# A mask product on GpSimd that waits for VectorE's low part of x, in a graph-network kernel on one core

## The chip, the cores and the metric

One core of a Trainium2 chip runs the whole program. The metric is device microseconds of one execution; the time before is the median of three timed runs. One further execution was profiled. Engines are named as the profile names them: PE (TensorE; PEld is its weight load), DVE (VectorE), ACT (ScalarE), POOL (GpSimd), SP (the engine that issues nearly all DMAs).

## What is computed

64 graphs of 128 nodes with 256 features, `x` [64, 128, 256], an adjacency matrix `adj` [64, 128, 128] and a node mask. Two residual blocks, each with a layer norm behind it:

```python
# block 1
q, k = split(x @ Wqk); v = x @ Wv
agg = einsum('bij,bjd->bid', adj, k * mask)
w = mask / sqrt(256) * sum(q * agg, -1)
x = layernorm(x + softmax(w, axis=1)[..., None] * v)
# block 2: two hypergraph convolutions, H = (adj != 0)
h = relu(Dn * H @ (Be * H.T @ (x @ W1.T)) + b1)
h = layer_norm(h, gamma, beta)
y = Dn * H @ (Be * H.T @ (h @ W2.T)) + b2
x = layernorm(x + (y + x))
```

`Dn` and `Be` are inverses of the weighted degrees and of the column counts of H.

## The kernel before

The 64 graphs are worked on in 16 groups of four (GR = 4). Every engine has its program written out by hand, in order, with semaphores between the engines. The body is a `step(g, n, m, ...)`, in which three groups are in flight: group g is in block 2, group n = g + 1 in block 1, and group m = g + 2 is being loaded and prepared. There are 14 steps that have an m (groups 2 to 15) and one more without. Most inputs have two buffers, chosen by `par`, the parity of the group. A product in full precision is made of three matmuls from a high and a low part of each operand (`split_product`, L263), so ACT writes a rounded high part and DVE the rest, the low part.

What happens to x of group m, near the end of a step:
- ACT: `xt_high` (L481) writes `xt_hi` once PE has done the v product of group n.
- DVE: `x1_aggregate` (L674, L677) writes `ve1`, `g_scale` (L630) writes `gp`, `x1_bias` (L681) writes `nmr1`, `xt_low` (L601) writes `xt_lo` of group m from the two SBUF tiles `xt_in` and `xt_hi`, `square_sums` (L704) reduces a PSUM tile to `ssq`. The next step begins with `hidden_stats` (L711 `hmu`, L714, L717 `hve`), the incidence `ht` (L609), `u_rows` (L725 `u`), `zt_low` (L687) and `dots` (L636), which reads `am`.
- POOL: `x1_rstd` (L920) writes `rstd1`, then `masked_adj` (L915) writes `am`, the product of `a_in` and `mask_in`, 128x512 from SBUF. The next step begins on POOL with `hidden_rstd` (L943, `rs`), and `r_scale` (L908, L909).
- PE: w2_product of group g, q_transposes (L387), and then the next step: t_product (which needs `xt_lo`), z_product (L357), s_product (L315), c2_product (L409, which needs `u`), w1_product and so on. w_transpose (L321) needs `w_col` from `dots`.
- ACT: `x1_apply` (L514) needs `nmr1`; after it `u_copy` of the last two rows (L522), which `hidden_stats` needs; then `t_copy` (L485).
- SP: stores and reloads `dn` through DRAM (L211, L214), then loads the transposed adjacency (L181), the adjacency and the mask (L185, L187; `masked_adj` waits for both, and each load of a buffer waits for the `am` made from its old content), x (L191) and, in the next step, xt (L177).

`am` has one buffer; `masked_adj` also waits for `w_ready`, that is for the `dots` of the group before.

Of the kernel before, what the change touches and what calls it, by code (L numbers as in the profile page):

```python
# [25 lines left out]
def wait(eng, sem, value):  # L26

    if isinstance(value, int) and value <= 0:
        return
    eng.wait_ge(sem, value)  # L30


def build_program(nc, xr, xt_dram, adj, adj_t, nodemask, mask_rows, wqk_t, wv, w1_t, w2_t, vecs, b2, out):
# [12 lines left out]
    with ExitStack() as ctx:  # L46
# [844 lines left out]
        def _(pool):  # L891
# [20 lines left out]
            def masked_adj(m):  # L912
                pool.wait_ge(am_loaded[m.par], 16 * AM_LOADS * (m.half + 1))
                wait(pool, s["w_ready"], m.n)
                Q.tensor_tensor(am[:], a_in[:, m.par], mask_in[:, m.par], ALU.mult).then_inc(s["am_ready"], 1)  # L915

            def x1_rstd(n):
# [36 lines left out]
            def step(g, n, m, last, late=False):  # L954
                if last:
                    hidden_rstd(last)
                    pool.wait_ge(s["u_ready"], last.n * GR + GR)
                r_scale(n)
                base_rows(g)
                square_pair(g, 0)  # L960
                if last and not late:
                    final_rstd(last)
                square_pair(g, 1)
                square_blocks(g)
                x1_rstd(n)
                if late:
                    final_rstd(last)
                if m:
                    masked_adj(m)

            setup()
            first = Group(0, 0)
            r_scale(first)
            masked_adj(first)
            pool.wait_ge(s["wv_hi_ready"], 1)
            Q.tensor_tensor(wv_lo[:], wv_raw, wv_hi[:].bitcast(F32), ALU.subtract).then_inc(s["wv_lo_ready"], 1)
            masked_adj(Group(0, 1))
            pool.wait_ge(s["b2_loaded"], 16)
            Q.tensor_scalar(b2_half[:], b2_rows[:], 0.5, 1.0, ALU.mult, ALU.mult).then_inc(s["b2_ready"], 1)
# [66 lines left out]
```

## Time and profile before

| | us |
|---|---|
| timed runs | 416.91, 417.88, 418.67 |
| median | 417.88 |
| profiled execution, its own time | 415.76 |
| its span, first to last instruction | 414.0 |
| PE busy | 400.1 (97% of the span) |
| DVE busy | 327.9 (79%) |
| ACT busy | 258.2 (62%) |
| POOL busy | 207.7 (50%) |

The span leaves 1.76 us of the profiled execution's time outside. PE's mean granted clock was 0.995 of full speed. Shares are averages over the whole span; what a wait costs is read where it stands in a step.

### The profile page before, as it was taken

How to read it: one execution, taken by the hardware profiler on the slowest of the kernel's cores; microseconds unless marked ns; L12 is line 12 of the kernel's file. 1: busy time of each engine (PE TensorE's matmuls, PEld its weight loads, DVE VectorE, ACT ScalarE, POOL GpSimd, SP SyncE). 2: the span in 40 equal slices, each digit the busy share in tenths (PEclk: the TensorE clock that was granted, in tenths of full speed). 3: DMA queues.
4: the chain of work that ended last, by engine and by line, in shares of the span. 5: the costliest groups of instructions: out<-in, count | busy, mean ns of one | idle time of the engine just before them, and what ended most of it. 6: DMA issues, size and time to landing. Idle time of an engine off the chain costs nothing. (4 is left out here: it accounts for less than half of the span.)

```text
span 414.0 us, 7788 instructions
## 1 busy us (share of the span) xinstructions
PE 400.1 (97%) x2648; PEld 360.4 (87%) x2648; DVE 327.9 (79%) x1082; ACT 258.2 (62%) x457; POOL 207.7 (50%) x174
## 2 busy tenths in 40 slices
PE   8999999999999999999999999999999999999893
PEld 7788989899898989889898998889899898989681
DVE  2576778797888879788787978879797887877775
ACT  3457465666857566674866668476576747655573
POOL 0565546464654646255454636446364564744242
PEclk9999999999999999999999999999999999999998
DMA  8822406142241615025161323416132151510002
GB/s 268 284 76 43 162 3 203 53 128 88 64 181 52 203 53 167 38 75 182 52 202 52 103 106 71 182 52 203 53 105 102 63 193 51 154 51 27 23 29 102
DMA packets 19487, 44.48 MB, mean 107 GB/s; under 512 B 4340, under 2 KB 4468, under 8 KB 19444
## 3 DMA queue, kind: packets, MB, share of 16 engines
q1 hardware_dynamic: 19160, 43.20, 32.1%
q10 hardware_dynamic: 288, 0.79, 0.5%
q8 instruction: 21, 0.34, 0.3%
q14 instruction: 18, 0.15, 0.1%
HBM read 35.56 MB, written 8.42 MB: 106 GB/s over the span
## 5 line engine op out<-in xcount | busy, mean ns | idle before, releaser
L263 PE MATMUL ps<-w_hi,h_lo 128*128 128x258 f32 x256 | 74.0, 289 | 0.0
L263 PE MATMUL ps<-w_hi,h_hi 128*128 128x258 f32 x256 | 73.0, 285 | 0.0
L263 PE MATMUL ps<-w_lo,h_hi 128*128 128x258 f32 x256 | 72.3, 282 | 0.0
L692 DVE TENSOR_TENSOR h_lo<-h,h_hi 128x512 fp32r<-128x512 f32 x64 | 56.9, 889 | 18.8 <-ACT h_hi L498 18.5
L495 ACT ACTIVATE h<-ps,vec_cols 128x512 f32<-128x512 f32 x64 | 43.5, 680 | 34.6 <-PE ps L263 33.6
L930 POOL TENSOR_TENSOR q<-sq 128x512 f32<-128x512 f32 x31 | 44.4, 1433 | 38.6 <-ACT sq L502 38.6
L925 POOL TENSOR_TENSOR base<-x,b_half 128x1024 f32<-128x1024 f32 x16 | 38.7, 2420 | 49.6 <-DVE f L735 48.7
L263 PE MATMUL ps<-zt_hi,w_lo 128*128 128x512 f32 x128 | 55.9, 437 | 0.0
L263 PE MATMUL ps<-zt_hi,w_hi 128*128 128x512 f32 x128 | 50.9, 398 | 0.0
L263 PE MATMUL ps<-zt_lo,w_hi 128*128 128x512 f32 x128 | 50.6, 395 | 0.0
L514 ACT ACTIVATE x<-r,nmr,rstd 128x256 f32<-128x256 f32 x64 | 33.3, 591 | 26.5 <-DVE nmr L681 26.5
L263 PEld LDWEIGHTS ps<-w_lo,h_hi 128*128 128x128 f32 x256 | 48.8, 191 | 0.0
L263 PEld LDWEIGHTS ps<-w_hi,h_hi 128*128 128x128 f32 x256 | 48.5, 189 | 0.0
L263 PEld LDWEIGHTS ps<-w_hi,h_lo 128*128 128x128 f32 x256 | 48.4, 189 | 0.0
L498 ACT CAST h_hi<-h 128x512 fp32r<-128x512 f32 x64 | 39.8, 621 | 2.0
L263 PE MATMUL ps<-wv_hi,xt_lo 128*128 128x256 f32 x128 | 37.2, 291 | 0.0
L522 ACT COPY u<-ps 128x258 f32<-128x258 f32 x64 | 22.1, 368 | 24.1 <-PE ps L263 24.0
L263 PE MATMUL ps<-wv_hi,xt_hi 128*128 128x256 f32 x128 | 35.5, 278 | 0.0
L263 PE MATMUL ps<-wv_lo,xt_hi 128*128 128x256 f32 x128 | 35.4, 277 | 0.0
L502 ACT ACTIVATE sq<-h 128x1024 f32<-128x1024 f32 x32 | 33.8, 1055 | 0.0
L951 POOL TENSOR_TENSOR rstd<-ve,neg_half 128x4 f32<-128x4 f32 (+1 forms) x17 | 20.8, 1224 | 25.6 <-issue 21.1
L357 PEld LDWEIGHTS ps<-gp,x 128*128 128x128 f32 x256 | 31.0, 192 | 2.9 <-issue 1.7
(108 smaller groups left out, 996.4 us busy)
## 6 DMA issues: line engine op xcount, KB each, us to landing
xt_in<-in_xt SPq DMA_DIRECT2D x16, 512.0 KB, 7.8
x_in<-in_x SPq DMA_DIRECT2D x16, 512.0 KB, 7.5
out_x<-y SPq DMA_DIRECT2D x15, 512.0 KB, 2.6
at_in<-in_adj_t SPq DMA_DIRECT2D x16, 256.0 KB, 5.6
a_in<-in_adj SPq DMA_DIRECT2D x16, 256.0 KB, 5.7
mask_in<-in_nodemask SPq DMA_DIRECT2D x16, 256.0 KB, 6.5
dn_rows<-dn_dram SPq DMA_DIRECT2D x16, 256.0 KB, 4.6
f<-in_w_t SPq DMA_DIRECT2D x2, 512.0 KB, 9.0
```

What stands on the lines that cost most here:

```text
L263: mm = nc.tensor.matmul(o, w[a], m[b], start=first and j == 0, stop=last and j == 2)
L357: mm = nc.tensor.matmul(ps_zt[:, c, k * N:(k + 1) * N], x1[:, g.par, k, c * P:(c + 1) * P], gp[:, g.par, k, :], start=True, stop=True)
L495: nc.scalar.activation(h[:, hc, :], ps[:, W1_BANK[hc], :], ACT.Relu, bias=vec_cols[:, hc:hc + 1]).then_inc(s["h_ready"], 1)
L498: nc.scalar.copy(h_hi[:, hc, :], h[:, hc, :]).then_inc(s["h_hi_ready"], 1)
L502: nc.scalar.activation(sq[:, 2 * half:2 * half + 2, :], h[:, 2 * half:2 * half + 2, :], ACT.Square).then_inc(s["sq_ready"], 1)
L514: nc.scalar.activation(x1[:, n.par, k, :], r1[:, k, :], ACT.Identity, bias=nmr1[:, k:k + 1], scale=rstd1[:, k:k + 1]).then_inc(s["x1_ready ...
L522: nc.scalar.copy(u0[:, k, :], ps[:, bank[k], 0:W2N]).then_inc(s["u0_ready"], 1)
L692: V.tensor_tensor(h_lo[:, hc, :], h[:, hc, :], h_hi[:, hc, :].bitcast(F32), ALU.subtract).then_inc(s["h_lo_ready"], 1)
L925: Q.tensor_tensor(base[:], x1[:, g.par], b2_half[:].unsqueeze(1).to_broadcast([P, GR, D]), ALU.add).then_inc(s["base_ready"], 1)
L930: Q.tensor_tensor(q1[:, half, :], sq[:, 2 * half, :], sq[:, 2 * half + 1, :], ALU.add).then_inc(s["q1_ready"], 1)
L951: Q.tensor_tensor(rstd2[:, part], ve2[:, part], neg_half[:, part], ALU.pow).then_inc(s["rstd2_ready"], len(ks))
```

## The change

In POOL's `masked_adj(m)` a third wait is added, for all groups but the first two: the product starts only when `xt_lo` of the same group m has been written. The count `m.n + 1` is right because `xt_lo_ready` is raised once per group, in order.

```diff
             def masked_adj(m):
                 pool.wait_ge(am_loaded[m.par], 16 * AM_LOADS * (m.half + 1))
                 wait(pool, s["w_ready"], m.n)
+                if m.n > 1:
+                    pool.wait_ge(s["xt_lo_ready"], m.n + 1)
                 Q.tensor_tensor(am[:], a_in[:, m.par], mask_in[:, m.par], ALU.mult).then_inc(s["am_ready"], 1)
```

## Rows read from the trace of the kernel before

**Rows 1.** The page: an engine's busy time, share of the span and instructions.

```profile
PE 400.1 (97%) x2648; PEld 360.4 (87%) x2648; DVE 327.9 (79%) x1082; ACT 258.2 (62%) x457; POOL 207.7 (50%) x174
```

**Rows 2.** Waits of PE's weight loads, 60 to 360 us: total, times, longest.

```profile
PEld ps L263 <- DVE xt_lo L601: 2.0, 2, 1.0
```

**Rows 3.** Timeline of PE, z_product in every second step: start, duration, what.

```profile
145.36 1.95 PE L357 MATMUL ps<-gp,x 128*128 128x128 f32 x16
...
194.46 1.95 PE L357 MATMUL ps<-gp,x 128*128 128x128 f32 x16
...
242.47 1.95 PE L357 MATMUL ps<-gp,x 128*128 128x128 f32 x16
...
291.57 1.95 PE L357 MATMUL ps<-gp,x 128*128 128x128 f32 x16
```

**Rows 4.** Timeline of POOL, an ordinary step; idle time and its end in brackets.

```profile
237.19 1.02 POOL L920 TENSOR_TENSOR rstd<-ve,neg_half 128x4 f32<-128x4 f32 x1 [0.80 <-DVE ve L677]
239.02 1.68 POOL L915 TENSOR_TENSOR am<-a_in,mask_in 128x512 f32<-128x512 f32 x1 [0.81 <-DMA mask_in<-in_nodemask]
242.00 1.01 POOL L943 TENSOR_TENSOR rs<-hve,neg_half 128x4 f32<-128x4 f32 x1 [1.30 <-issue]
```

**Rows 5.** Timeline of DVE, the same step.

```profile
236.94 0.17 DVE L677 TENSOR_SCALAR ve<-mv 128x4 f32<-128x4 f32 x1
...
238.24 0.16 DVE L681 SCALAR_TENSOR_TENSOR nmr<-mv,rstd 128x4 f32<-128x4 f32 x1
238.32 1.22 DVE L601 TENSOR_TENSOR xt_lo<-xt_in,xt_hi 128x1024 fp32r<-128x1024 f32 x1
...
241.15 0.17 DVE L711 SCALAR_TENSOR_TENSOR hmu<-u 128x4 f32<-128x4 f32 x1 [1.01 <-ACT u L522]
...
243.06 1.64 DVE L725 SCALAR_TENSOR_TENSOR u<-u,rs,cbeta 128x256 f32<-128x256 f32 x4
...
246.35 0.29 DVE L636 CUSTOM_DVE_ANT_0 dot_junk<-ps,am 128x128 f32<-128x128 f32 x1
```

**Rows 6.** Timeline of PE's weight loads, the same step.

```profile
239.59 0.19 PEld L263 LDWEIGHTS ps<-xt_hi,m_lo 128*128 128x128 f32 x1
```

**Rows 7.** Timeline of POOL, a long step.

```profile
261.21 1.02 POOL L920 TENSOR_TENSOR rstd<-ve,neg_half 128x4 f32<-128x4 f32 x1 [0.80 <-DVE ve L677]
262.20 1.29 POOL L915 TENSOR_TENSOR am<-a_in,mask_in 128x512 f32<-128x512 f32 x1
```

**Rows 8.** Timeline of DVE, an earlier long step and the same one.

```profile
165.14 1.24 DVE L681 SCALAR_TENSOR_TENSOR nmr<-mv,rstd 128x4 f32<-128x4 f32 x1
...
262.26 1.25 DVE L681 SCALAR_TENSOR_TENSOR nmr<-mv,rstd 128x4 f32<-128x4 f32 x1
263.43 1.21 DVE L601 TENSOR_TENSOR xt_lo<-xt_in,xt_hi 128x1024 fp32r<-128x1024 f32 x1
```

**Rows 9.** Timeline of PE's weight loads, the same long step.

```profile
264.69 0.19 PEld L263 LDWEIGHTS ps<-xt_hi,m_lo 128*128 128x128 f32 x1 [1.03 <-DVE xt_lo L601]
```

**Rows 10.** Timelines of POOL and DVE, `am` beside the reduction of PSUM.

```profile
215.41 1.30 POOL L915 TENSOR_TENSOR am<-a_in,mask_in 128x512 f32<-128x512 f32 x1 [1.22 <-DMA mask_in<-in_nodemask]
...
215.44 0.68 DVE L704 TENSOR_REDUCE ssq<-ps 128x4 f32<-128x512 f32 x1
```

**Rows 11.** Timeline of POOL, `am` in the first and last of the 14 steps.

```profile
44.55 2.07 POOL L915 TENSOR_TENSOR am<-a_in,mask_in 128x512 f32<-128x512 f32 x1 [0.42 <-DMA mask_in<-in_nodemask]
...
359.64 2.18 POOL L915 TENSOR_TENSOR am<-a_in,mask_in 128x512 f32<-128x512 f32 x1 [0.31 <-DMA mask_in<-in_nodemask]
```

**Rows 12.** Waits over the whole span: total, times, longest.

```profile
POOL rstd L951 <- issue: 21.1, 14, 2.3
...
POOL am L915 <- DMA mask_in<-in_nodemask: 11.4, 13, 2.2
```

**Rows 13.** Timeline of PE's weight loads, c2_product of the ordinary step.

```profile
245.93 1.60 PEld L409 LDWEIGHTS ps<-u,gp 128*128 128x128 f32 x8
```

**Rows 14.** The tile `mask_in`: its DMAs from issue to landing.

```profile
DMA to landing us min/median/max: 5.2/6.5/10.8
```

## The prediction

> **What bounds the kernel now.** I read the page first. TensorE (PE) is busy for 97% of the span [rows 1], at a mean granted clock of 0.995, so a microsecond is won only where PE stands still. Next I asked for PE's waits between 60 and 360 us, where the steps repeat: its weight loads wait for another engine in two places only, both for `xt_lo` from VectorE (DVE), 2.0 us together [rows 2]. Then I measured the period. The starts of z_product taken two steps apart lie 49.10, 48.01 and 49.10 us from one another [rows 3]: an ordinary step is 24.00 us, and in the two pairs of 49.10 one step has 1.09 us too much. I looked at both kinds of step on POOL, DVE and PE.
>
> Ordinary step: POOL finishes `rstd1` at 238.21, then waits 0.81 us for the DMA of the mask and starts the product `am` at 239.02 [rows 4]. By then DVE has done `nmr1` in 0.16 us and is inside `xt_lo` (238.32 to 239.54) [rows 5]. `am` takes 1.68 us, where it takes 1.29 or 1.30 when DVE isn't in such an instruction [rows 7, 10]; so POOL is held until `xt_lo` ends, and DVE loses nothing. PE loads its first x weights at 239.59, with no gap [rows 6].
>
> Long step: the mask is already there. `am` starts at 262.20, as `rstd1` ends [rows 7]. `nmr1`, issued 0.06 us later, takes 1.25 us instead of 0.16 [rows 8]: it is held until POOL's product ends. `xt_lo` then runs from 263.43 to 264.64, and PE's first weights wait 1.03 us, to 264.69 [rows 9]. The other such step has the same `nmr1`, 1.24 us from 165.14 on [rows 8]. So the two engines exclude one another when both read from SBUF, and the first to start wins.
>
> **The change, part by part.** One wait is added for groups 2 to 15, 14 products. Nothing else moves; SP's queue issues the same transfers. Queued behind `am` on POOL are only the next step's `hidden_rstd` and what follows.
>
> *Removed: the long steps.* `xt_lo` needs `nmr1` before it on DVE, and `am` now needs `xt_lo`, so `am` can't come in front of either. Each such step gives back 1.25 - 0.16 = 1.09 us [rows 5, 8], of DVE's time; PE's period says the same 1.09 [rows 3]. ScalarE's x1 waits for `nmr1` as well, so it comes back with it. In the profiled execution: 2 x 1.09 = 2.2 us, 415.76 to 413.6.
>
> *Moved: `am` in the ordinary step.* It starts where `xt_lo` has signalled. DVE's hand-off to POOL takes 0.08 us (237.11 to 237.19) [rows 4, 5], so `am` would run from 239.62 to 240.91, against an end at 240.70 now: 0.2 us later. DVE's next work is a reduction of PSUM, which runs beside `am` undisturbed, 0.68 us at 215.44 [rows 10]. The next one that can be held is `hmu` at 241.15 [rows 5]: 0.24 us of cover. `rs`, the next on POOL, starts at 242.00 [rows 4]: 1.1 us of cover. `am`'s reader `dots` comes at 246.35 [rows 5]. SP's reload of the same buffers stands two steps later. Cost: nothing. Where the mask lands later than that anyway, as at 215.41 [rows 10], the wait adds at most 0.2 us, in the same cover.
>
> The Trainium skill ("SBUF — State Buffer", section "Who interferes with whom") says that a VectorE instruction with two SBUF inputs and a GpSimd one that reads SBUF exclude each other for the whole instruction, that the first issued wins, and that tensor_reduce never takes part. The trace agrees: 1.25 us against 0.16, and 0.68 us unchanged for the reduction. By that rule `hmu`, which has two SBUF inputs, is the one to be hit if `am` comes late; the sum is the same.
>
> *If the wait's hand-over is slow.* The trace has no POOL wait for `xt_lo`, so I bound it: 0.08 us from below, and from above the longest unexplained stand of POOL, 2.3 us [rows 12]. Call X the delay from the end of `xt_lo` to the start of `am`. `hmu` is held only for X between 0.32 and 1.61. In the worst place, 1.6, `am` ends at 2.89 and `rs` starts at about 3.74 instead of 2.46 after `xt_lo`, 1.28 late. `u` is ready at 244.70 and PE reads it at 245.93 [rows 5, 13], 1.23 us of cover; so 0.05 us a step would come through, 0.7 us in 14 steps. At X = 2.3, `am` ends at 3.59, `rs` is 1.13 late, and that is covered. I take 0.08, the nearest row; both ends cost nothing.
>
> **From the profiled execution to the timed runs.** That execution took 415.76 us, 1.15, 2.12 and 2.91 us less than the three timed runs. I have to decide what that distance is. In the steady part the mask's DMA is the only transfer that a compute engine waits for: 13 waits, 11.4 us [rows 12]. Whether a step is long depends on that landing: in the 14 steps POOL's idle time ahead of `am` was 0 twice, six times from 0.31 to 0.63 (the first and the last step are such) [rows 11], and six times from 0.81 to 1.28. The mask takes 5.2 to 10.8 us to land, 6.5 in the median [rows 14]; a landing 0.5 us sooner would make six steps long instead of two (four of the six values are under 0.5). So the timed runs, whose traces I don't have, may well have 3, 4 or 5 long steps: 2 + 1.15/1.09 = 3.1, 2 + 2.12/1.09 = 3.9, 2 + 2.91/1.09 = 4.7. Without them, taking 3, 4 and 4: 416.91 - 3.27 = 413.6, 417.88 - 4.36 = 413.5, 418.67 - 4.36 = 414.3. The mean is 413.8 us. I forecast this.
>
> **The rivals.**
> - *Only the two seen.* The distance to the timed runs is something else (the start of the kernel, say, where every engine waits for DMAs), and a timed run has two long steps too: 417.88 - 2.18 = 415.7 us. For it: nothing ties a timed run to the count of a profiled one. Against it: 1.76 us between timed runs must vary somewhere, and this is the one place in the steady part whose length varies.
> - *No change.* The timed runs hold hardly any long steps, or a freed `xt_lo` is followed by another stall of PE, so that the time stays near 417.9. For it: in the ordinary step PE's weights come 0.05 us after `xt_lo` [rows 5, 6], so DVE has no reserve there. Against it: the ordinary steps have the same order, and PE's weight loads don't wait for DVE in any of them [rows 2].
> - *Slower: `am` is late and takes `rs` with it.* The chain is `am`, `rs`, `u`, c2_product on PE. It reaches PE from X = 1.17 + 1.23 = 2.40 us on, one for one in 14 steps. To be slower than 417.9 by 2.1 us it has to eat 2.1 + 4.1 = 6.2 us, 0.44 a step, so X = 2.84: 420.0 us. For it: POOL does stand 2.3 us once without a reason that the profile shows. Against it: every hand-off from DVE to POOL that I can read is about 0.1 us.
>
> **How the numbers follow.** About 0.5% (2.1 us) is what a measurement of this kernel can tell from no change: 415.8 to 420.0 is the same. Chances: the forecast 0.53, only the two seen 0.22, no change 0.16, slower 0.09. The second lies on the edge (2.18 us), and I split it in halves. Faster 0.53 + 0.11 = 0.64; same 0.11 + 0.16 = 0.27; slower 0.09. The range starts at 412.8, since five long steps out of the slowest run give 418.67 - 5.45 = 413.2 and 0.4 is left for the start of the kernel; it ends at 416.6, beyond the second rival and the upper place of the bound (415.7 + 0.7). The likeliest case alone: 413.0 to 414.6.
>
> **What the changed kernel's profile should show.** No `nmr1` (L681) above 0.2 us; every two z_products two steps apart 48.01 us from one another; no PE wait for `xt_lo`; each `am` from 0.08 us after the end of `xt_lo` or later, all of 1.28 to 1.30 us and none of 1.6 to 2.2; `hmu` 0.17 us; `rs` still 2.46 us after the end of `xt_lo`; a span near 411.8. The prediction is wrong if the periods shrink and the timed median doesn't, or if the timed runs lose only 2 us, or if `hmu` or `rs` are late by more than 1.2 us.

## The result and the profile after

The changed kernel takes 413.48 us in the median (413.37 to 413.62, 4 runs), the kernel before 418.08 us (416.91 to 418.67, 4 runs: the three known before and a fourth of 418.28 us): ratio 0.9895, 95% interval 0.987 to 0.9921. It is faster by about 1%, 4.6 us. Its profiled execution took 413.39 us with a span of 411.6 us, against 415.76 and 414.0. The spread is smaller too: 0.25 us between the four timed runs where it was 1.76 us. Not all spread is gone with this wait, however: variants below in which `am` can't come in front of `xt_lo` either had single runs about 1 us above the rest (414.72 us where the other five were 413.11 to 413.76), and what that 1 us is stays open. One run of the kernel before, among the 17 that were timed beside the first experiments, took 664.74 us at a granted clock of 0.559 where the others had 0.996 or more; it counts in no ratio.

The page of the changed kernel says that PE, DVE and ACT do the same work:

```profile
PE 399.1 (97%) x2648; PEld 359.5 (87%) x2648; DVE 326.2 (79%) x1082; ACT 258.4 (63%) x457; POOL 203.0 (49%) x174
```

Beside [rows 1], DVE has lost 1.7 us and POOL 4.7 us of busy time at the same number of instructions. This is time in which an engine was held inside an instruction, which the profile counts as busy: the group of `nmr1` went from 4.8 to 2.6 us and that of `am` from 26.0 to 20.8 us, and small changes elsewhere, such as 0.5 us more in `p_row`, take some of it back. The timeline of PE, z_product in every second step, answers to [rows 3]:

```profile
97.09 1.95 PE L357 MATMUL ps<-gp,x 128*128 128x128 f32 x16
...
145.12 1.95 PE L357 MATMUL ps<-gp,x 128*128 128x128 f32 x16
...
193.16 1.95 PE L357 MATMUL ps<-gp,x 128*128 128x128 f32 x16
...
241.19 1.95 PE L357 MATMUL ps<-gp,x 128*128 128x128 f32 x16
...
289.20 1.95 PE L357 MATMUL ps<-gp,x 128*128 128x128 f32 x16
```

The distances are 48.03, 48.04, 48.03 and 48.01 us; the two of 49.10 us are gone. PE's weight loads wait for no other engine between 60 and 360 us, where [rows 2] had 2.0 us for `xt_lo`. The tile `am` (minimum, median, maximum in ns of one, then what POOL waited for; `am`'s line is L917 now):

```profile
L917 POOL TENSOR_TENSOR am<-a_in,mask_in x16: 1269/1297/1308, 11.9 to 358.5; 128x512 f32<-128x512 f32 x16
its engine sat idle before it (us, times) until:
  DVE xt_lo L601: 21.0, 14
  DMA mask_in<-in_nodemask: 3.1, 1
```

No `am` is longer than 1.31 us, where [rows 11] had 2.07 and 2.18. POOL now stands 21.0 us for `xt_lo`, and that costs nothing. One ordinary step of the changed kernel, POOL and then DVE, against [rows 4] and [rows 5]:

```profile
235.91 1.02 POOL L922 TENSOR_TENSOR rstd<-ve,neg_half 128x4 f32<-128x4 f32 x1 [0.80 <-DVE ve L677]
238.43 1.30 POOL L917 TENSOR_TENSOR am<-a_in,mask_in 128x512 f32<-128x512 f32 x1 [1.50 <-DVE xt_lo L601]
240.72 1.01 POOL L945 TENSOR_TENSOR rs<-hve,neg_half 128x4 f32<-128x4 f32 x1 [0.99 <-issue]
```

```profile
236.96 0.16 DVE L681 SCALAR_TENSOR_TENSOR nmr<-mv,rstd 128x4 f32<-128x4 f32 x1
237.04 1.22 DVE L601 TENSOR_TENSOR xt_lo<-xt_in,xt_hi 128x1024 fp32r<-128x1024 f32 x1
238.18 0.68 DVE L704 TENSOR_REDUCE ssq<-ps 128x4 f32<-128x512 f32 x1
239.88 0.17 DVE L711 SCALAR_TENSOR_TENSOR hmu<-u 128x4 f32<-128x4 f32 x1 [1.01 <-ACT u L522]
```

`nmr1` takes 0.16 us in all 14 steps. `am` starts 0.17 us after `xt_lo` ends, and ends at 239.73, 0.15 us ahead of `hmu`. `rs` starts 2.46 us after `xt_lo`, as before.

### The profile page after: what moved, and what is told of

Read it like the earlier page. It is cut to its first block and busy times, and to the rows that moved or that the text cites. A ratio compares the mean times of both kernels' runs of the same rounds, so it can differ in the third digit from the quotient of the medians.

```text
span 411.6 us, 7788 instructions
## 1 busy us (share of the span) xinstructions
PE 399.1 (97%) x2648; PEld 359.5 (87%) x2648; DVE 326.2 (79%) x1082; ACT 258.4 (63%) x457; POOL 203.0 (49%) x174
## 5 line engine op out<-in xcount | busy, mean ns | idle before, releaser
L953 POOL TENSOR_TENSOR rstd<-ve,neg_half 128x4 f32<-128x4 f32 (+1 forms) x17 | 20.8, 1225 | 25.6 <-issue 21.0
```

The costliest lines, as they stand in the source:

```text
L953: Q.tensor_tensor(rstd2[:, part], ve2[:, part], neg_half[:, part], ALU.pow).then_inc(s["rstd2_ready"], len(ks))
```

## The experiments

Ten runs. Each "long" step below is one whose `nmr1` or `xt_lo` is held by `am`; I counted them in each trace. Times of the kernel before on the same chips: its medians were 418.23 us (17 runs, beside the first four experiments), 417.57 (15, beside the next four) and 416.97 (23, beside the last two), with single runs from 414.78 to 421.12 us.

**The mask early, without the wait.**

```diff
 # in load_over(old, m)
 load_at(m)
-sp.wait_ge(s["am_ready"], old.n + 1)
-load_am(m)
...
 # at the head of SP's part of a step
 load_xt_over(g, m)
+sp.wait_ge(s["am_ready"], g.n + 1)
+load_am(m)
```

> The kernel before, without the new wait; the loads of adjacency and mask are issued at the head of SP's part of a step instead of behind the store and reload of dn, so the mask is there in every step. If a mask that is there when rstd1 ends is what makes a step long, all 14 steps are long: nmr1 takes 1.25 us in each, PE waits 1.03 us for xt_lo in each, and the time is that of the changed kernel and 14 x 1.09: 413.5 + 15.3 = 428.7 us. If the long steps of the kernel before had another cause (DMA traffic late in the step, say) and the new wait only went along with it, earlier loads help or do nothing: 413 to 418 us.

Measured 427.67 us (427.4 to 427.71), ratio to the kernel before 1.0215, interval 1.0177 to 1.0254. All 14 steps are long (`nmr1` 1.23 to 1.25 us). PE's weight loads, 60 to 380 us (total, times, longest):

```profile
PEld ps L263 <- DVE xt_lo L601: 13.0, 13, 1.0
```

13 of the 14 reach PE; in the first one, `xt_lo` ending at 46.43, PE doesn't wait. So an earlier load, which by itself looks like an improvement, costs 9.4 us here.

**The same with the wait.** The edit above on the changed kernel.

> The same early loads, with the new wait. If the wait alone decides who goes first, no step is long however early the mask is: 413.5 us, and am starts 0.17 us after xt_lo in all 14 steps. If earlier DMA traffic costs something of its own, it shows here: above 414.5 us. This run against the one with early loads and no wait gives the price of the order alone, 15.3 us by my count.

Measured 413.90 us (413.75 to 414.03); no step is long, and `am` starts 0.16 to 0.17 us after `xt_lo` in all 14. The order alone is worth 427.67 - 413.90 = 13.8 us when the mask is always early. That is short of my 15.3 us by the first step, 1.09 us, and by 0.3 us in another.

**A wait for `nmr1` only.**

```diff
-pool.wait_ge(s["xt_lo_ready"], m.n + 1)
+pool.wait_ge(s["nmr1_ready"], m.n)
```

> The changed kernel with its wait moved to an earlier point: am waits for nmr1 of the step, not for xt_lo. xt_lo starts 0.08 us after nmr1 does, before the signal of nmr1 can start am, so xt_lo is the first of the two: am is held behind it and takes up to 2.2 us, and DVE loses nothing: 413.5 us, ratio to the changed kernel 1.00. If it is xt_lo itself that has to be ended before am (the rival), am gets in front of xt_lo in some steps: PE waits for xt_lo again, up to 1.3 us a step, above 415 us.

Measured 413.42 us (413.11 to 414.72, 6 runs), like the changed kernel. No step is long. In eight steps the mask had landed in time, and `am` started 0.96 or 0.97 us ahead of the end of `xt_lo`, behind its start, and took 2.12 or 2.13 us. One of them, POOL and then DVE:

```profile
261.17 2.12 POOL L917 TENSOR_TENSOR am<-a_in,mask_in 128x512 f32<-128x512 f32 x1 [0.37 <-DVE nmr L681]
```

```profile
260.83 0.16 DVE L681 SCALAR_TENSOR_TENSOR nmr<-mv,rstd 128x4 f32<-128x4 f32 x1 [0.15 <-POOL rstd L922]
260.92 1.22 DVE L601 TENSOR_TENSOR xt_lo<-xt_in,xt_hi 128x1024 fp32r<-128x1024 f32 x1
```

POOL is held, DVE isn't. What helps is that DVE is first, not that `xt_lo` is done.

**The mask late, without any wait.** SP issues x before adjacency and mask.

```diff
-sp.wait_ge(s["am_ready"], old.n + 1)
-load_am(m)
 sp.wait_ge(s["r1_ready"], (old.n + 1) * GR)
 load_x(m)
+sp.wait_ge(s["am_ready"], old.n + 1)
+load_am(m)
```

> The kernel before, without the new wait; SP issues x ahead of adjacency and mask, 512 KB, so the mask lands more than 1 us later. Theory: am can no longer start as rstd1 ends, no step is long, and the time is that of the changed kernel, 413.5 us, though nothing waits for xt_lo. am starts up to 1.7 us after the end of xt_lo and holds hmu up in some steps, which its cover of 1.2 us takes. Rival (the wait itself does something else that is good): 416 to 418 us, as before.

Measured 413.85 us (413.51 to 414.7, 6 runs), ratio 0.9915 (0.9889 to 0.9941); no step is long. The gain is there without the new wait. The edit also loads x earlier; no engine waits for x between 60 and 360 us in the kernel before, so the gain isn't that. `am` now hits `hmu` in several steps. The worst of them, POOL and then DVE:

```profile
119.95 1.30 POOL L915 TENSOR_TENSOR am<-a_in,mask_in 128x512 f32<-128x512 f32 x1 [2.94 <-DMA mask_in<-in_nodemask]
121.95 1.01 POOL L943 TENSOR_TENSOR rs<-hve,neg_half 128x4 f32<-128x4 f32 x1 [0.70 <-issue]
```

```profile
119.97 1.31 DVE L711 SCALAR_TENSOR_TENSOR hmu<-u 128x4 f32<-128x4 f32 x1 [1.01 <-ACT u L522]
```

`am` is ahead by 0.02 us, `hmu` is held for 1.14 us, `rs` comes 3.60 us after `xt_lo` (ended at 118.35) instead of 2.46, which is 1.14 us late, and PE doesn't wait.

**The kernel before, again, twice.**

> The kernel before, once more, for the count of its long steps. If the distance between the first profiled execution (415.76 us, 2 long steps) and the timed runs is long steps, this profiled execution has a time of 413.6 + 1.09 x its number of long steps, and a number other than 2. If the distance is something else, time and number don't go together.

> The kernel before, a further profiled execution, for the count of its long steps: time = 413.6 + 1.09 x the number of steps whose nmr1 takes over 1 us, if long steps are all that varies.

The first such execution took 419.08 us with five long steps (10 runs of it: median 419.06, 417.81 to 421.34), the second 420.03 us with six. Waits of PE's weight loads in the one and then in the other, 60 to 380 us:

```profile
PEld ps L263 <- DVE xt_lo L601: 5.2, 5, 1.1
```

```profile
PEld ps L263 <- DVE xt_lo L601: 6.2, 6, 1.1
```

| profiled execution | long steps | 413.6 + 1.09 x steps | time, us |
|---|---|---|---|
| changed kernel | 0 | 413.6 | 413.39 |
| before, first | 2 | 415.8 | 415.76 |
| before, second | 5 | 419.05 | 419.08 |
| before, third | 6 | 420.1 | 420.03 |

Time and number go together within about 0.2 us. In the first step of the third execution the order was the other way by 0.01 us: `xt_lo` started at 44.12 and took its 1.22 us, `am` started at 44.13 and took 2.35. One of the five long steps of the second has another form: `am` comes after `nmr1`, 0.03 us ahead of `xt_lo`. POOL, then DVE:

```profile
288.46 1.29 POOL L915 TENSOR_TENSOR am<-a_in,mask_in 128x512 f32<-128x512 f32 x1
```

```profile
288.41 0.16 DVE L681 SCALAR_TENSOR_TENSOR nmr<-mv,rstd 128x4 f32<-128x4 f32 x1
288.49 2.34 DVE L601 TENSOR_TENSOR xt_lo<-xt_in,xt_hi 128x1024 fp32r<-128x1024 f32 x1
```

**`am` later: behind `hve`, and behind `be`.** To see how much lateness the step takes.

```diff
-pool.wait_ge(s["xt_lo_ready"], m.n + 1)
+pool.wait_ge(s["hve_ready"], (m.n - 1) * GR)   # one run
+pool.wait_ge(s["be_ready"], m.n + 1)           # another run
```

> The changed kernel with its wait moved later: am waits for hve, which ends 2.3 us after xt_lo. am ends at 3.8, rs starts there instead of at 2.46 after xt_lo, 1.33 late, against a cover of 1.23 on the way by u to PE: 0.1 us a step, 1.4 us in all: 414.9 us. If the cover is larger than the rows say, 413.5; if it is smaller or if lateness grows from step to step, above 417.

Measured 414.97 us (414.59 to 416.16, 10 runs). The number was right and its reason wrong. `rs` is 1.27 us late in each step, and 13 steps still take 24.0 us; PE waits once, 1.25 us, at 95.48. In that step POOL's sum of squares came 0.02 us ahead of the low part of the second hidden block. POOL, then DVE:

```profile
83.86 1.29 POOL L932 TENSOR_TENSOR q<-sq 128x512 f32<-128x512 f32 x1 [1.30 <-ACT sq L502]
```

```profile
83.88 1.82 DVE L692 TENSOR_TENSOR h_lo<-h,h_hi 128x512 fp32r<-128x512 f32 x1
```

It takes 0.68 us in all other steps. The delay turned the order of another pair.

> Later still: am waits for be of the next step, which ends 3.6 us after xt_lo. am ends at 5.1, rs 2.65 us late, 1.42 us a step beyond the cover: 413.5 + 14 x 1.42 = 433.4 us, and PE waits for u ahead of c2_product. If another wait takes over (z, f), the time differs; if am's place didn't matter beyond the lock (the rival), 413.5 to 415.

Measured 445.65 us (445.19 to 445.95), ratio 1.067 (1.0629 to 1.0711); I was 12 us too low, at 2.30 us a step instead of 1.42. PE's weight loads, 60 to 380 us, 12 steps:

```profile
PEld ps L335 <- DVE dn L625: 14.0, 12, 1.2
PEld ps L263 <- DVE xt_lo L601: 13.0, 12, 1.2
PEld ps L321 <- DVE w_col L636: 2.5, 12, 0.2
```

PE waits for `dn` and `xt_lo`, hardly for `u`: its weight loads for c2_product stand 0.2 us a step, in the step below from 236.01 to 236.19, and the first row of `u` is done at about 236.07. DVE in that step:

```profile
235.59 1.67 DVE L725 SCALAR_TENSOR_TENSOR u<-u,rs,cbeta 128x256 f32<-128x256 f32 x4 [2.44 <-POOL rs L945]
...
240.99 2.56 DVE L692 TENSOR_TENSOR h_lo<-h,h_hi 128x512 fp32r<-128x512 f32 x1 [0.18 <-ACT h_hi L498]
...
243.65 1.33 DVE L651 TENSOR_SCALAR p_row<-e_row,e_inv 4x128 f32<-4x128 f32 x1
```

And POOL in the same step:

```profile
240.58 2.42 POOL L927 TENSOR_TENSOR base<-x,b_half 128x1024 f32<-128x1024 f32 x1 [2.07 <-DVE f L735]
243.61 1.29 POOL L932 TENSOR_TENSOR q<-sq 128x512 f32<-128x512 f32 x1 [0.61 <-ACT sq L502]
```

After 2.44 us for `rs`, `h_lo` of the first block takes 2.56 us and `p_row` 1.33, both behind POOL's instructions. `h_lo` stood behind POOL's `base` in the changed kernel too, where it took 1.6 us; it is now held longer. `p_row` took 0.27 us there, with POOL's sum of squares 0.88 us behind it; now the sum of squares comes first, at 243.61, 0.04 us ahead. So one more pair has changed its order, in each of the 12 steps, and another holds DVE longer. That these two make the 2.30 us is read from the trace; I made no run that takes either away.

**The later pair guarded.** The kernel with `am` behind `hve`, and in `square_pair`:

```diff
 pool.wait_ge(s["sq_ready"], g.n * 2 + half + 1)
+if half == 0:
+    pool.wait_ge(s["h_lo_ready"], g.n * HC + 2)
```

> The run with am behind hve, and one more wait: POOL's first sum of squares waits for the low part of the second hidden block. In the trace of the run before it, 13 of 14 steps kept 24.0 us and one was 1.25 us long: there the sum of squares (from 83.86) got in front of h_lo (83.88, 1.82 us instead of 0.68). If that order is the whole excess of 1.4 us, it goes: 413.6 us, ratio to the changed kernel 1.00, no h_lo of the second block above 0.7 us. If the excess is the cover of u that is overrun (my expectation on record for that run), it stays: 414.9 us.

Measured 414.67 us (414.25 to 414.97, 12 runs). Neither expectation holds as it stands. The long step is nearly gone: at the same place PE waits 0.30 us instead of 1.25, and no `h_lo` of the second block is above 0.69. But all steps grew, by the start of z_product in neighbouring steps:

```profile
242.10 1.95 PE L357 MATMUL ps<-gp,x 128*128 128x128 f32 x16
...
266.16 1.95 PE L357 MATMUL ps<-gp,x 128*128 128x128 f32 x16
```

24.06 us instead of 24.00, and 24.06 to 24.08 in the other steps. The sum of squares runs later and holds the low part of the third block (0.74 or 0.75 us, not 0.68). 0.07 us in each of 13 steps and the 0.30 us are 1.2 us, which is what this run is above the changed kernel. So 0.06 us on DVE comes out as 0.06 us a step: in the ordinary step the way through DVE to `xt_lo` is as long as PE's own work. That reading fits the two traces; I made no run for it alone.

**`am` behind `rs`, in POOL's order.** No new wait; `masked_adj(m)` is moved from the end of a step to the next one, right behind `hidden_rstd`.

```diff
 if last:
     hidden_rstd(last)
+    if n.n > 1:
+        masked_adj(n)
...
-if m:
-    masked_adj(m)
```

> The kernel before without the new wait; am is moved in POOL's order, behind rs of the next step, so xt_lo can't meet it. u, with two SBUF inputs, needs rs and is issued 0.05 us after it, as am starts: am is first, u is held for 1.25 us in each step, as late as in the run with am behind hve. Theory: no steady loss (u's way to PE covered 1.27 us there), but steps in which a later pair changes its order: 413.5 to 416 us. If u isn't held (the exclusion isn't general), 413.5 flat with u at 1.65 us; if PE waits for u, over 418.

Measured 413.60 us (413.16 to 414.65, 10 runs), ratio to the kernel before 0.9923 (0.9903 to 0.9943). POOL and DVE of a step:

```profile
242.07 1.27 POOL L915 TENSOR_TENSOR am<-a_in,mask_in 128x512 f32<-128x512 f32 x1
```

```profile
242.16 2.64 DVE L725 SCALAR_TENSOR_TENSOR u<-u,rs,cbeta 128x256 f32<-128x256 f32 x4
```

`u` takes 2.64 us instead of 1.64 [rows 5], held in every step, and the time is that of the changed kernel. Being held is free where there is cover, and costs its whole length ahead of `xt_lo`.

## Why the prediction was right, and which steps missed

*The removed long steps*: right. 1.09 us for each is what the four profiled executions show, and forcing them or removing them in three other ways moves the time as told. The sentence that the two engines exclude one another when both read from SBUF is too wide, though. With `am` behind `hve`, POOL and then DVE:

```profile
241.94 1.28 POOL L917 TENSOR_TENSOR am<-a_in,mask_in 128x512 f32<-128x512 f32 x1 [3.83 <-DVE hve L717]
```

```profile
242.35 0.28 DVE L609 TENSOR_SCALAR_CACHE_REDUCE ht<-at_in 128x128 f32<-128x128 f32 x1
...
242.68 0.57 DVE L612 TENSOR_SCALAR cnt<-cnt 128x4 f32<-128x4 f32 x1
```

`ht` reads a tile in SBUF and takes its usual 0.28 us beside `am`; `cnt`, with one tile from SBUF as well, takes 0.57 us instead of 0.17. Which instruction is held has to be read for each. Nothing in the forecast hangs on it, as all pairs that it counts have two inputs of DVE in SBUF.

*From the profiled execution to the timed runs*: right, and this decided the forecast. By the profile alone the gain was 2.2 us; the timed runs had more long steps. Two further executions of the kernel before with five and six of them bear out that their number varies between executions. The median before, 418.08, corresponds to (418.08 - 413.48) / 1.09 = 4.2 of them. The timed runs themselves left no traces, so their count is inferred, and the argument that the spread can only be long steps was too strong: the variants without long steps had single runs about 1 us high as well. One reading was off without changing the sum: the 13 waits and 11.4 us of [rows 12] are those of the whole span, of which one, 2.25 us for group 1 at 17.40, is before the 14 steps. The rival with two in every run (415.7 us) falls, and so does no change.

*The forecast*: 413.8 us against 413.48. I had kept one long step in the slowest of the three runs in the mean (414.3); none is left.

*`am` in the ordinary step*: the cost of nothing was right, a term in it was off. I took the hand-off as 0.08 us from `ve1` to `rstd1`; it is 0.17 us. So `hmu` has 0.15 us of cover, not 0.24.

*The bound for a slow hand-over*: the worst place, with `am` just ahead of `hmu`, I priced at 0.05 us a step. The run with the late mask had it, at 1.60 us after `xt_lo`, and lost nothing in that step. Two terms were off. `rs` was 1.14 us late, not 1.28: I had counted the 0.17 us of `hmu` itself once more behind the end of `am`. And the cover on `u`'s way is about 2.4 us, not 1.23. I had taken it from the end of all four rows of `u`, but c2_product waits for them one by one (L408), and the first row is done 0.48 us after `u` starts, at 243.54 in [rows 5], where PE reads it at 245.93 [rows 13]. The runs bear this out: `rs` 1.27 us late costs PE no wait for `u`, and 2.55 us late costs 0.2 us.

*The price of the rival on the slower side*: this step was wrong. I let lateness beyond 2.40 us come through one for one on the way by `u`. At 2.5 us nothing leaks there, and at 3.8 us a step loses 2.30 us: PE waits for `dn` and `xt_lo`, and in the trace DVE's later instructions fall behind POOL's and are held in turn, which is the likely cause and not shown by a run of its own. The rival didn't occur, since the hand-off is 0.17 us; what its X of 2.84 us would have cost lies between these two runs, and none had it.

The Trainium skill ("SBUF — State Buffer", section "Who interferes with whom") says that issue order decides who blocks. The runs agree to some hundredths of a microsecond: 0.02 us ahead was enough for POOL against `hmu` and `h_lo`, 0.03 against `xt_lo`.

## What to carry to other kernels

Where two engines exclude one another, look for the same instruction with two durations (`nmr1`, 0.16 and 1.25 us), and ask which order of the pair delays the engine that bounds the kernel; a wait that fixes the good order costs nothing if the waiting engine has cover. If that order hangs on the landing of a DMA, one profile shows only one draw of it: the spread of the timed runs hints at how much more there is to win, further profiled executions show it, and an earlier load can make it worse. After such a wait, check the pairs behind it: `rs` 1.27 us late turned one pair around in one step, 2.55 us late another in each of 12.

## What the runs showed of the hardware that I had not expected

- An instruction of DVE with one tensor from SBUF and a scalar column, `p_row` (4x128), was held by POOL too: 1.33 us instead of 0.27 in the run with `am` behind `be`. So was `cnt` (128x4), 0.57 us instead of 0.17 with `am` behind `hve`.
- The hand-off from DVE to `am`, which stands behind three waits, took 0.17 us; from DVE to `rstd1`, also in front of an idle POOL, 0.08 us. Whether the number of waits is the cause was not tried.
- Of two instructions released 0.02 us from each other, the second lost 1.14 us for that.
